# Two products of constants ahead of each wait for normalised tokens

## The edit

TensorE first waits for the first of its two banks to be free (before: after the wait for the tokens), then does two f32 products of constants, identity (128 x 128) by the first two of the stored rows (128 x 512), into that bank, and then waits for the normalised tokens. The products are left out for key 0. The transposes overwrite the bank; nothing reads what the products leave.

```diff
                 elif kind == "tokens":
                     if p == j.phases - 1:
+                        wait_free(j.ps[0])
+                        if j.key:
+                            for _ in range(2):
+                                e.matmul(j.ps[0].it[:, :], ident[:, :], rows[:, 0:2, :].rearrange("p a b -> p (a b)"),
+                                         start=True, stop=True)
                         e.wait_ge(*(j.normal2 if j.second else j.normal))
                         for k in range(KD):
-                            wait_free(j.ps[k])
+                            if k > 0:
+                                wait_free(j.ps[k])
                             for i in range(CT):
                                 m = turn(j.ps[k].it[:, i * P:(i + 1) * P], j.xn.it[:, i * D + k * P:i * D + (k + 1) * P])
                             m.then_inc(j.turned[k][0], 1)
```

## What the kernel has to compute

```python
x = x + tanh(g_xattn[0]) * _L0_xattn_ref(_layernorm(x), ctx_768, ...)
x = x + tanh(g_ffn[0]) * _L0_ffn_ref(_layernorm(x), ...)       # 8 experts, top 2, and a shared one
x = x + tanh(g_xattn[1]) * _L1_xattn_ref(ctx_768, _layernorm(x), mask, ...)
x = x + tanh(g_ffn[1]) * _L1_ffn_ref(_layernorm(x), ...)       # 8 linear experts, top 2
x = x + tanh(g_xattn[2]) * _L2_xattn_ref(_layernorm(x), ctx_768, ctx_768, ...)
x = x + tanh(g_ffn[2]) * _L2_ffn_ref(_layernorm(x), ...)       # product keys and an MLP
x = x + tanh(g_xattn[3]) * _L3_xattn_ref(_layernorm(x), ctx_768, ...)
x = x + tanh(g_ffn[3]) * _L3_ffn_ref(_layernorm(x), ...)       # 8 experts, top 2
```

## Where the time went without the edit

| | |
|---|---|
| time, median of 3 | 3441.84 us |
| the profiled execution's own time | 3436.95 us |
| its span | 3434.9 us |
| mean granted TensorE clock | 0.906 |
| TensorE matmul busy | 3044.5 us (89%), 16312 instructions |
| VectorE busy | 1968.7 us (57%) |
| ScalarE busy | 1346.4 us (39%) |
| chain that ended last, by engine | TensorE 68%, VectorE 21%, ScalarE 5%, issue 4% |

### One profiled run, no edit

One profiled execution on the slowest core, in us unless ns is written; L12 is line 12 of the kernel. 1 busy time (PEld: TensorE's weight loads), 2 busy tenths in 40 slices (PEclk: granted clock), 3 DMA queues, 4 the chain that ended last, 5 costly groups with the idle time before them and its releaser, 6 DMA issues.

```text
span 3434.9 us, 43876 instructions
## 1 busy us (share of the span) xinstructions
PE 3044.5 (89%) x16312; PEld 2498.9 (73%) x16312; DVE 1968.7 (57%) x4557; ACT 1346.4 (39%) x2358; POOL 186.2 (5%) x230
## 2 busy tenths in 40 slices
PE   5899997888777799999996987877899999989999
PEld 4798996565655688888884665655678787869998
DVE  5545445555555487777545555655578787444443
ACT  2475554333122243333443333032333333535554
POOL 1100000100013000000001000012000000000000
PEclk9799998888776999999997888767999999979999
DMA  2001111000100100100110000000101001001111
GB/s 79 19 32 44 50 44 42 1 1 1 35 7 22 61 32 31 44 25 31 44 42 1 1 1 16 25 6 24 62 31 44 25 31 43 19 31 50 50 50 38
DMA packets 33806, 105.83 MB, mean 31 GB/s; under 512 B 4220, under 2 KB 8931, under 8 KB 33213
## 3 DMA queue, kind: packets, MB, share of 16 engines
q1 hardware_dynamic: 33597, 103.02, 8.9%
HBM read 100.91 MB, written 2.10 MB: 30 GB/s over the span
## 4 chain that ended last, share of the span: by engine, by line
PE 68%; DVE 21%; ACT 5%; issue 4%; POOL 1%; DMA 0%; SPq 0%; DVEq 0%; ACTq 0%; POOLq 0%
PE bank L1034 14%; PE bank L1035 13%; PE bank L1036 13%; PE bank L1420 7%; PE bank L1049 6%; PE bank L1332 3%; PE bank L1352 3%; DVE P L2310 2%; PE bank L1505 2%; DVE MASK L2311 2%; DVE P L1801 1%; PE bank L1246 1%; DVE MASK L2317 1%; DVE P L2319 1%; PE bank L1385 1%
## 5 line engine op out<-in xcount | busy, mean ns | idle before, releaser
L1733 ACT ACTIVATE H_raw<-bank,cols 128x512 f32<-128x512 f32 x544 | 373.9, 689 | 809.9 <-PE bank L1036 809.2
L1420 PE MATMUL bank<-W_raw,H_raw 128*128 128x256 f32 x2176 | 523.7, 384 | 23.6 <-DVE X L2181 21.8
L1034 PE MATMUL bank<-XT_hi,W_hi 128*128 128x512 f32 x1088 | 479.0, 440 | 6.4 <-DVE W_lo L1930 2.9
L1420 PEld LDWEIGHTS bank<-W_raw,H_raw 128*128 128x128 f32 x2176 | 414.6, 192 | 92.1 <-issue 28.3
L1035 PE MATMUL bank<-XT_lo,W_hi 128*128 128x512 f32 x1088 | 431.5, 397 | 0.0
L1036 PE MATMUL bank<-XT_hi,W_lo 128*128 128x512 f32 x1088 | 429.2, 394 | 0.0
L1049 PE MATMUL bank<-ident,P 128*128 128x128 f32 (+1 forms) x1360 | 236.8, 326 | 169.3 <-DVE P L1801 101.9
L2174 DVE TENSOR_TENSOR H_lo<-H_raw,H_hi 128x512 fp32r<-128x512 f32 x272 | 187.9, 692 | 275.4 <-ACT H_hi L1736 273.9
L1049 PEld LDWEIGHTS bank<-ident,P 128*128 128x128 f32 (+1 forms) x1360 | 189.0, 172 | 212.7 <-DVE P L1801 111.7
L1034 PE MATMUL bank<-W_hi,H_hi 128*128 128x256 f32 x1088 | 308.4, 283 | 1.3 <-DVE X L2181 1.1
L1036 PE MATMUL bank<-W_hi,H_lo 128*128 128x256 f32 x1088 | 308.3, 283 | 0.0
(11 more groups left out here) (268 smaller groups left out, 5227.1 us busy)
## 6 DMA issues: line engine op xcount, KB each, us to landing
W_raw<-in_blocks SPq DMA_DIRECT2D x136, 512.0 KB, 3.3
V_raw<-in_blocks SPq DMA_DIRECT2D x37, 512.0 KB, 3.9
X<-in_x SPq DMA_DIRECT2D x4, 512.0 KB, 7.0
V_whole<-in_up_embed SPq DMA_DIRECT2D x2, 1024.0 KB, 5.5
out<-X SPq DMA_DIRECT2D x4, 512.0 KB, 2.9
P<-in_ctxw SPq DMA_DIRECT2D x5, 256.0 KB, 4.1
rows<-in_rows SPq DMA_DIRECT2D x1, 1024.0 KB, 5.1
P<-in_ctxw SPq DMA_DIRECT2D x5, 128.0 KB, 4.6
```

Of the source, the lines that this page charges most:

```text
L1034: e.matmul(out, lh, rh, start=first, stop=False, skip_group_check=True)
L1420: m = e.matmul(out, raw[:, i * P:(i + 1) * P], j.wd[f // 4].hold.it[2][:, f % 4 * D:(f % 4 + 1) * D], start=f == 0 and i % 2 == 0, stop=f ...
L1733: e.activation(raw[:, :], j.ups[p].it[:, :], ACT.Gelu, bias=bias).then_inc(j.gelu[p][0], 1)
```

## A guess before measuring

TensorE was taken to bound the expert stages, a chain through VectorE's normalising, TensorE's transposes and copies the middle stages. A cost of 22 us less 14 us of regained clock gave 8 us more: 3449 us, range 3432 to 3464.

## Timing with the edit

Change in run time: +0.37%.

The changed kernel takes 3453.15 us (median of 8 runs, 3447.75 to 3461.4), the kernel before 3440.07 us (median of 8, 3437.13 to 3446.13). The ratio is 1.0037, with a 95% interval of 1.0026 to 1.0048: slower by 13 us.

What follows compares the result with a forecast made beforehand.

Steps and rivals of the forecast that it cites:

- A pair costs 1.95 us at full and 3.71 us at half clock: Ahead of 28 TensorE waits: two added f32 products of 512 columns take 1.95 us at full clock, 3.71 us at half.
- The pairs cost 22 us in all: Sum of added cost: some 14 us at about eight jobs with little or no wait, some 8 us at low clock.
- 14 us come back through the clock: Transposes and work behind waits: shorter idleness may keep full clock, 2 us in six jobs and a little in others.
- where a job had waited 2.21 us: Job at 887 us, clock already low: a pair of 3.71 us was to run over the wait by 1.5 us.
- the wait of 3.38 us: TensorE wait: 1.4 us idle left behind the pair; full clock may save 0.9 us of transposes, perhaps as much behind.
- they stand among expert work, where TensorE is the bound, and pay 1.2 to 1.95 us each: About eight jobs with no wait or only 0.7 us, as at 1797 and 1100 us: some 14 us in all.

## Afterwards

### Why the prediction was right in time and wrong in its sum

The prediction was 3449 us (3432 to 3464); the measured time is 3453.15 us against 3440.07 us. Direction and range held. Its steps (a pair is the two added products of one job, 28 pairs in all):

- **A pair costs 1.95 us at full and 3.71 us at half clock.** It measured 1.88 to 1.98 and up to 3.78 us, and moved the work behind it by 1.7 us at full clock.
- **The pairs cost 22 us in all: 14 us at about eight jobs with no wait or only 0.7 us, 8 us where the clock is low and the wait short.** Instruction by instruction the 28 pairs delay the transposes behind them by 23.4 us in the trace after, and two of them win 1.75 us. The six jobs without a wait pay 10.4 us together, the two with 0.7 us pay 2.9 us, and six at low clock pay 1.0 to 2.0 us each. This step was right.
- **14 us come back through the clock.** In the trace 14.5 us came back (16.1 us of span = 23.4 us of cost + 7.2 us of the next point - 14.5 us). Some of it is what was forecast: where a job had waited 2.21 us its transposes went from 1.97 to 1.04 us. Some is not. At the wait of 3.38 us, which was to keep 1.4 us of idleness and the full clock, the clock was low before the pair began: the pair took 3.78 us, the whole wait, and the transposes still 1.71 us. And 2.6 us between 2270 and 2340 us of the kernel before are none of the pairs': four kernels without a pair near win 2.5 to 2.6 us there too, so the one trace of the kernel before was slow at that place. The size was right, in part by luck.
- **The step that failed: "they stand among expert work, where TensorE is the bound, and pay 1.2 to 1.95 us each".** For the two jobs at 308 and 320 us the price was mis-sized. Their pairs cost 3.7 us themselves, and the work behind them lost 7.2 us more in the trace after, because the granted clock fell from 1.00 to 0.50 at 317 us and again at 331 us, with TensorE busy all the time. By the medians the two pairs are worth 6.9 us, so the loss behind them is some 3 us in a typical execution of the whole change; the intervals of the two ratios leave that difference open by 5 us. The clearest sign is the run with fp32r products of the same length in the same two jobs: 7.3 us more (4.8 to 11.0 by its interval) for 3.8 us of their own delays. I had looked for clock only behind waits.

The main cause of the slowdown is TensorE time spent where there was no wait, in the two jobs of the first dense expert stage made dearer by the clock behind it. Without the two pairs there the kernel took 3446.3 us instead of 3453.15: they are 6.9 of the 13 us, for 3.7 us of work. Alone they cost 5.2 us (3445.85 against 3440.63). For the other half the evidence is weaker. The kernel with the 22 other pairs, without all six that have no wait, took 3439.8 us, no different from 3440.63 us before; with the four pairs of later expert stages put back it took 3446.3 us, so these four are worth 6.5 us there, for 6.7 us of their own delays in the trace after. But with these four alone the kernel took 3434.92 us, 5.7 us less than before, and that isn't explained.

That the clock can fall without f32 products of constants and without any added product near is shown by two runs, each by one trace. With fp32r products of the same length in the same two jobs the clock fell at the same instructions (321 and 335 us) and the kernel took 7.3 us more. With nothing added there, only pairs more than 200 us earlier, the clock fell behind the same router products. Eight of ten falls read between 300 and 352 us in the eight traces have the block of 24 router products of 8 columns right ahead of them. The block stands in the kernel before too: at 313 us the clock stayed up behind it, but behind another such block it fell at 1805.7 us, also with TensorE busy. That the time at which a block comes decides is what the record of the clock suggests (next paragraph); no run set that time by design. With products added at 308 us it fell in three of three traces, without in one of five, and a shift of 4.3 us from earlier work brought no fall.

The record of the granted clock keeps a rhythm that does not start with the program: the moments 3.413 us apart stand elsewhere against it in each trace. Two kernels that are the same program up to there, and whose first router blocks came 1.4 and 1.3 us late, had different outcomes, 2.8 us of further delay and none by 335 us. In the trace with 22 pairs the block (314.40 to 317.14 us) lay whole between two such moments, 314.25 and 317.66 us, and the clock fell at the second. In that with 26 pairs a moment, 315.63 us, stood in the middle of the block (314.33 to 317.06 us), and the clock stayed at 1.00. The table's 16 blocks agree: the eight with a fall have 2.4 us or more of their length between two such moments, the eight without at most 1.7 us. This is a reading of eight traces: at about 1812 us blocks with 2.18 and 2.23 us between two moments had different outcomes (no fall before, one with the pair at 149 us). An idle gap was not needed: TensorE was busy for 34.94 of the 35 us in which the clock fell.

What stays open: why the kernel with the four late pairs alone took 5.7 us less than before, though two of the four cost 3.4 us in its trace; and how much of each median is the edit and how much the places at which its stretches happen to meet the clock. Single executions differ by 4.1 us at 100 us and 6.9 us at 1600 us at instructions up to which the program is the same, so effects of this size can be read from one trace only where an instruction's own wait or duration shows them. The parts measured alone (two, four and 22 pairs) add up to -1.3 us where the whole is +13 us, and no run here resolves that sum.

### What to carry to other kernels

Fill a wait on TensorE only where a wait is: price every place by the idle time ahead of its instruction, and leave out those that have none. 22 fillers, 20 of them inside waits of 1.26 us and more, made no difference (3439.8 against 3440.63 us), so they were no gain either; the six outside cost 13 us on top of them, though four of these six alone did not. A pair of fixed length also did little for the clock in long waits: behind 10.5 us of idleness that were left the transposes still took 1.97 us, as before. In this kernel small shifts and the clock together made differences of some microseconds of either sign, even between executions of the same instructions. Compare many runs, and test a shift of plain work before believing that an edit of 0.2% did what it was meant to.

### What was unexpected of the hardware

- The granted clock fell to 0.50 while TensorE was busy without a gap (34.94 of 35 us), right behind 24 products that stream 8 columns each in 2.6 us. Over 35 us it was 0.76 in the mean, and cost 7 us. Behind another such block it fell in the kernel before as well, at 1805.7 us.
- With one pair of useless products at 149 us the kernel took 0.1% less (ratio 0.9989, 0.9980 to 0.9998), with four pairs in dense expert stages 0.15% less (0.9985, 0.9976 to 0.9993). The cause is open.
- Busy time and clock both rose with the change (3044.5 to 3099.9 us, 0.906 to 0.914), and the kernel was slower.
